# A graph-attention and mixture kernel: the column of a block's maxima in PSUM, and its shift formed from the positive part of a sum

## The chip, the cores and the metric

The kernel runs on one core of one Trainium2 chip. The metric is the device time of one execution in microseconds (us), lower is better. The median of 3 runs of the kernel before is 2444.87 us.

## What is computed

The reference adds a two-layer graph attention network and then a soft mixture of 64 experts to 1250 rows of 768 features, each behind a layer norm. The change touches the first attention layer alone (8 heads of 96 features):

```python
h = (x @ W).reshape(n, heads, out_c)
al_s = jnp.einsum('nhc,hc->nh', h, a_src)
al_d = jnp.einsum('nhc,hc->nh', h, a_dst)
e = jax.nn.leaky_relu(al_s[src] + al_d[dst], NEG_SLOPE)     # NEG_SLOPE = 0.2
m = jax.ops.segment_max(e, dst, num_segments=n)
ex = jnp.exp(e - m[dst])
z = jax.ops.segment_sum(ex, dst, num_segments=n)
alpha = ex / (z[dst] + 1e-16)
out = jax.ops.segment_sum(h[src] * alpha[:, :, None], dst, num_segments=n)
```

For a target node let M be the largest `al_s` over its incoming edges and a its own `al_d`. The leaky rectifier grows with its argument, so m = leaky(M + a), and the kernel needs the shift 0.2 a - leaky(M + a) for every target node and head.

## The kernel before

The edges are counted into a dense matrix of 1250 x 1250 counts (lines 901 to 967), and both attention layers are computed as dense passes over it. The first layer runs in 16 blocks (`NBLK`): 8 heads times two halves of 625 target nodes. A block goes through 10 tiles of 125 source nodes, so that there are 160 units. For each unit:

- ScalarE computes the positive part of 0.8 (al_s + al_d) into one of 4 buffers `RL` (`upper`, L648);
- GpSimd adds the block's row of shifts, held on every partition in `R2B`, to that buffer (`add`, L529);
- ScalarE takes the exponential into one of two PSUM buffers `XB` (`exponential`, L657); it may not start before VectorE is done with the unit two earlier;
- VectorE multiplies by the counts into one of 3 buffers `PR` (`weighted`, L1033);
- TensorE multiplies by the features and sums over the block (`gather`, L1406).

Ahead of it VectorE makes the shifts of a later block: `running_max` (L988, L992, L995) goes through 10 tiles for the masked maxima, TensorE turns them (L1387), and `shifts` (lines 997 to 1005), called by `columns`, forms a column of 125 x 5 shifts in four small operations. Each of them waits for the one before it through a semaphore (`c.step`). `columns` also takes the reciprocal of an earlier block's sums (L1012). TensorE turns the column into rows (L1412), VectorE copies them (`row_out`, L1024), and a DMA writes them to DRAM and two others read them back spread over the partitions (`spread_rows`): the shifts into `R2B`, the reciprocals into `RZB`, with which GpSimd scales a finished block (`scaled`, L535). The rest of a finished block is done by ScalarE (L664, L672, L674) and VectorE (L1042, `elu`).

The order of VectorE's work is written out by hand in lines 1044 to 1072: within block b, `columns(b + 2)` stands behind the unit with k = 6 and ahead of the one with k = 7, so each engine finds these four operations between two `weighted` units. VectorE works strictly in that order. In memory, `MCOL`, `TCOL`, `XCOL` and `COLS` are small SBUF tiles of 125 partitions; `ps` is the PSUM of 8 banks, of which banks 0 and 1 hold the running maxima, the turned maxima, `ZCOL` and `ROWP` in turn.

Behind the first layer follow the second (until about 823 us), the logits, and the experts, whose weights of 1536 KB are fetched 384 times. The first of these fetches waits for the last product of the second attention layer (`fetch`, `o2_psum`).

Of the kernel before, what the change touches and what calls it, by code (L numbers as in the profile page):

```python
# [16 lines left out]
NP = 125  # L17
# [14 lines left out]
SLOPE = 0.2  # L32
# [19 lines left out]
HT = NT // 2  # L52
# [43 lines left out]
def gnn_ffn(nc, x, src, dst, W1, a_src1, a_dst1, b1, W2, a_src2, a_dst2, b2,  # L96
            phi, ln_g, ln_b, w1, fb1, w2, fb2, out):
    with ExitStack() as ctx:
        WORDS = 53200
        arena = ctx.enter_context(nc.sbuf_tensor("arena", [128, WORDS], F32))  # L100
        ps = ctx.enter_context(nc.psum_tensor("ps", [128, 8, 512], F32))
# [4 lines left out]
        def at(off, *shape, parts=128, dtype=F32):  # L106

            n = 1
            for s in shape:
                n *= s  # L110
            size = 2 if dtype in (BF16, F16, U16) else 4
            words = (n * size + 3) // 4
            assert off + words <= WORDS, (off, words)
            v = arena[0:parts, off:off + words]
            if dtype != F32:
                v = v.bitcast(dtype)
            v = v[:, 0:n]
            if len(shape) == 2:
                v = v.rearrange("p (a b) -> p a b", b=shape[1])
            elif len(shape) == 3:  # L120
                v = v.rearrange("p (a b c) -> p a b c", b=shape[1], c=shape[2])
            elif len(shape) == 4:
                v = v.rearrange("p (a b c d) -> p a b c d", b=shape[1], c=shape[2], d=shape[3])
            return v
# [37 lines left out]
        SM = WK + 8599  # L162
# [2 lines left out]
        ALSC = at(SM + 208, NT, HEADS, parts=NP)  # L165
        ALSU = at(SM + 288, NT, HEADS, parts=NP)
        ALSL = at(SM + 368, NT, HEADS, parts=NP)
        MCOL = at(SM + 448, HT, parts=NP)
        TCOL = at(SM + 454, HT, parts=NP)
        XCOL = at(SM + 460, HT, parts=NP)  # L170
        COLS = at(SM + 466, 2, HT, parts=NP)
# [125 lines left out]
        XB = [ps[0:NP, 2 + 2 * s:4 + 2 * s, 0:HS2] for s in range(2)]  # L297
        OUTB = ps[0:HC + 1, 6:8, 0:HS2]
        ZCOL = ps[0:NP, 1, 128:128 + HT]
        ROWP = ps[0:2 * HT, 1, 256:256 + NP]  # L300
        ROWP2 = [ps[0:NT, 1 - q, 256:256 + NP] for q in range(2)]

        def PST(k, n, bank):

            v = ps[:, bank:min(bank + 3, 8), :].rearrange("p a (b n) -> p (a b) n", n=128)
            return v[:, k:k + n, 0:NP]
# [541 lines left out]
        def _(dve):  # L848
            v = nc.vector
            c = Chain(dve, dve_c)  # L850
# [52 lines left out]
            c = Chain(dve, count_c)  # L903
# [64 lines left out]
            c = Chain(dve, attend_c)  # L968
# [28 lines left out]
            def shifts(b):  # L997

                hf, h = b // HEADS, b % HEADS
                al = ALDC[:, HT * hf:HT * hf + HT, h]  # L1000
                dve.wait_ge(maxT_psum, b + 1)
                c.step(v.tensor_reduce(MCOL, PST(0, HT, 0)[0:NP], AX_X, ALU.max))
                c.step(v.scalar_tensor_tensor(out=TCOL, in0=MCOL, scalar=1.0, in1=al, op0=ALU.mult, op1=ALU.add))
                c.step(v.scalar_tensor_tensor(out=XCOL, in0=TCOL, scalar=SLOPE, in1=TCOL, op0=ALU.mult, op1=ALU.max))
                return v.scalar_tensor_tensor(out=COLS[:, 0, :], in0=al, scalar=SLOPE, in1=XCOL, op0=ALU.mult, op1=ALU.subtract)

            def columns(m):

                last = None
                if m >= 3:  # L1010
                    dve.wait_ge(z_psum, m - 2)
                    last = v.reciprocal(COLS[:, 1, :], ZCOL)  # L1012
                if m < NBLK:
                    if last is not None:
                        c.step(last)
                    last = shifts(m)
                last.then_inc(cols_ready, 1)

            def row_out(m):

                dve.wait_ge(row_psum, m + 1)
                if m >= 2:
                    dve.wait_ge(row_saved, 16 * m - 16)
                v.tensor_copy(ROWT[m % 2], ROWP).then_inc(row_ready, 1)  # L1024

# [73 lines left out]
            for n in range(NUNIT2):  # L1099
                u, k, base = NUNIT + n, n // 2, half(n % 2)  # L1100
                dve.wait_ge(e_ready, u + 1)
                if n % 2:
                    dve.wait_ge(p_ready, u)
                v.scalar_tensor_tensor(out=two(P2[k][:, base:base + HSP]), in0=XB[u % 2], scalar=1.0, in1=two(CNT3[:, k, base:base + HSP]),
                                       op0=ALU.min, op1=ALU.mult).then_inc(p_ready, 1)
# [188 lines left out]
        def _(pe):  # L1294
# [95 lines left out]
            def turn_z(b):  # L1390
# [3 lines left out]
                for j in range(HT):  # L1394
                    a = NP * j + b // HEADS
                    last = m.transpose(ZCOL[:, j:j + 1], OR[b % 3][0:1, a:a + NP], IDENT[0:1, 0:1])
                last.then_inc(z_psum, 1)
# [11 lines left out]
            def turn_rows(n):  # L1409

                pe.wait_ge(cols_ready, n + 1)
                m.transpose(ROWP, COLS.rearrange("p a j -> p (a j)"), IDENT[0:NP, 0:NP]).then_inc(row_psum, 1)  # L1412

# [308 lines left out]
```

## Time and profile before

| | us |
|---|---|
| runs of the kernel before | 2450.56, 2444.87, 2444.51 |
| their median | 2444.87 |
| profiled execution, its own time | 2448.32 |
| its span, first to last instruction | 2446.4 |
| stretch of the 14 blocks whose `columns` run beside GpSimd's additions | 262 to 552 |
| stretch in which the expert weights stream | 1005 to 2446 |
| busy in the whole span: TensorE / VectorE / ScalarE / GpSimd | 1794.9 / 810.8 / 495.0 / 333.7 |

The profile names the engines PE (TensorE), DVE (VectorE), ACT (ScalarE), POOL (GpSimd) and SP. `arena` is the one SBUF allocation, `ps` the PSUM; `arena<-ps,arena` reads as output, then inputs. L1003 is line 1003 of the kernel. A row's duration includes any time for which the instruction, already issued, is held up inside the engine. Matmul ends are modelled, and the spans on POOL are rough.

### The profile page before, as it was taken

The page shows a single profiled execution, that of the slowest core. Times are in us where ns is not written, and L with a number is a line of the kernel's source. Part 1 is how long each engine was busy: PE and PEld are TensorE (multiplying, and loading weights), DVE is VectorE, ACT ScalarE, POOL GpSimd, SP SyncE. Part 2 cuts the span into 40 slices and gives each one's busy share as a digit, 9 for nine tenths or more (in the row PEclk, how much of TensorE's full clock was granted, in tenths as well). Part 3 has the DMA queues.
Part 4 walks back from the last instruction along what each step waited for, and adds up shares of the span by engine and source line. Part 5 has one row for each costly group of instructions (what it writes and reads, how often), then busy time and mean ns, then how long its engine had stood idle before and what let it go on. Part 6 is the DMA issues. An engine that isn't in the chain of part 4 may idle for free.

```text
span 2446.4 us, 22990 instructions
## 1 busy us (share of the span) xinstructions
PE 1794.9 (73%) x9066; PEld 803.0 (33%) x9066; DVE 810.8 (33%) x1357; ACT 495.0 (20%) x705; POOL 333.7 (14%) x263
## 2 busy tenths in 40 slices
PE   4896577779999888767777676666667766665666
PEld 4554334445656444322222222222122222221122
DVE  4888999995324222210110110112111111100102
ACT  1122578886511022110010010010010010000000
POOL 1111577775430000000000000000000000000000
PEclk8998788889999999888888888888898889887988
DMA  6000211121050300499999999999999999999997
GB/s 159 1 0 11 76 55 51 49 58 49 28 127 1 155 0 0 176 424 424 425 423 425 425 422 425 425 424 425 425 414 425 425 424 425 425 423 425 425 414 308
DMA packets 125183, 649.58 MB, mean 266 GB/s; under 512 B 9832, under 2 KB 12916, under 8 KB 125087
## 3 DMA queue, kind: packets, MB, share of 16 engines
q1 hardware_dynamic: 123431, 645.87, 65.2%
q10 hardware_dynamic: 1656, 2.37, 0.4%
q8 instruction: 68, 1.11, 0.2%
q14 instruction: 28, 0.23, 0.0%
HBM read 640.37 MB, written 3.98 MB: 263 GB/s over the span
## 4 chain that ended last, share of the span: by engine, by line
DMA 45%; PE 29%; DVE 6%; ACT 5%; issue 3%; SPq 1%; POOL 1%; DVEq 0%; ACTq 0%
DMA arena<-in_L_ffn_w_dram 43%; PE ps L1682 6%; PE ps L1495 5%; PE ps L1650 5%; PE ps L1545 4%; PE ps L1457 2%; PE ps L1406 2%; ACT ps L657 2%; DVE arena L1033 1%; DMA arena<-row_dram 1%; ACT arena L648 1%; SPq L470 1%; PE ps L1573 1%; DVE ps L992 1%; PE ps L1610 1%
## 5 line engine op out<-in xcount | busy, mean ns | idle before, releaser
L1650 PE MATMUL ps<-arena 128*32 128x512 f32 x2304 | 346.8, 747 | 231.8 <-DMA arena<-in_L_ffn_w_dram 229.6
L1682 PE MATMUL ps<-arena 128*32 128x384 f32 x3072 | 358.7, 623 | 184.8 <-DMA arena<-in_L_ffn_w_dram 184.8
L1261 DVE SCALAR_TENSOR_TENSOR arena<-ps,arena 125x384 f32<-125x384 f32 x160 | 98.8, 618 | 509.1 <-PE ps L1610 506.9
L1406 PE MATMUL ps<-arena 125*97 125x313 f32 x640 | 227.2, 501 | 53.4 <-DVE arena L1033 47.3
L1682 PEld LDWEIGHTS ps<-arena 128*32 128x32 f32 x3072 | 108.7, 132 | 418.4 <-DMA arena<-in_L_ffn_w_dram 236.7
L529 POOL TENSOR_TENSOR arena<-arena 125x626 f32<-125x626 f32 x160 | 221.8, 1408 | 65.0 <-ACT arena L648 46.5
L1650 PEld LDWEIGHTS ps<-arena 128*32 128x32 f32 x2304 | 77.2, 128 | 453.0 <-DMA arena<-in_L_ffn_w_dram 261.6
L571 POOL COPY arena<-arena 128x384 f32<-128x384 f32 x14 | 6.7, 506 | 1175.6 <-PE ps L1650 1046.8
L1206 DVE RECIPROCAL arena<-ps 128x1 f32<-128x1 f32 x8 | 1.3, 168 | 491.2 <-PE ps L1573 491.2
L1406 PEld LDWEIGHTS ps<-arena 125*97 125x97 f32 x640 | 112.2, 189 | 154.0 <-DVE arena L1033 65.9
L657 ACT ACTIVATE ps<-arena 125x626 f32<-125x626 f32 x160 | 124.2, 777 | 70.7 <-DVE arena L1033 51.7
L1033 DVE SCALAR_TENSOR_TENSOR arena<-ps,arena 125x626 f32<-125x626 f32 x160 | 128.1, 802 | 30.0 <-ACT ps L657 30.0
L1495 PE MATMUL ps<-arena 125*125 125x384 f32 (+1 forms) x400 | 130.4, 486 | 0.8 <-ACT arena L680 0.8
L648 ACT ACTIVATE arena<-arena 125x626 f32<-125x626 f32 x160 | 128.3, 803 | 5.7 <-DMA arena<-al_dram 5.7
L1573 PE MATMUL ps<-arena 125*128 125x384 f32 (+1 forms) x320 | 126.7, 523 | 2.6 <-DVE arena L1188 2.6
L1610 PE MATMUL ps<-arena 128*125 128x384 f32 x320 | 124.1, 515 | 1.1 <-issue 1.1
L799 ACT ACTIVATE arena<-arena 128x1 f32<-128x1 f32 x8 | 1.6, 203 | 563.0 <-DVE arena L1214 563.0
L992 DVE SCALAR_TENSOR_TENSOR ps<-arena,ps 125x626 f32<-125x626 bf16 x128 | 111.0, 867 | 2.2
L1545 PE MATMUL ps<-arena 128*125 128x512 f32 x240 | 111.5, 624 | 0.0
L924 DVE TENSOR_SCALAR arena<-arena 125x400 f16<-125x400 f16 x320 | 87.9, 346 | 17.5 <-PE ps L1351 17.5
L1495 PEld LDWEIGHTS ps<-arena 125*125 125x125 f32 x400 | 74.2, 187 | 54.3 <-ACT arena L680 1.4
L1573 PEld LDWEIGHTS ps<-arena 125*128 125x128 f32 x320 | 57.9, 200 | 93.6 <-issue 71.2
(222 smaller groups left out, 1579.9 us busy)
## 6 DMA issues: line engine op xcount, KB each, us to landing
arena<-in_L_ffn_w_dram SPq DMA_DIRECT2D x384, 1536.0 KB, 15.8
arena<-in_x_dram SPq DMA_DIRECT2D x2, 3360.0 KB
arena<-al_dram SPq DMA_DIRECT2D x16, 313.0 KB, 4.0
arena<-row_dram SPq DMA_DIRECT2D x16, 312.5 KB, 3.9
arena<-row_dram SPq DMA_DIRECT2D x16, 273.4 KB, 4.4
out_dram<-arena SPq DMA_DIRECT2D x5, 672.0 KB
arena<-in_L_ffn_phi_dram SPq DMA_DIRECT2D x1, 3072.0 KB, 29.3
arena<-in_L_gnn_W_dram ACTq DMA_DIRECT2D x6, 384.0 KB, 11.3
```

The costliest lines, as they stand in the source:

```text
L529: g.tensor_tensor(RL[u % 4], RL[u % 4], R2B[b % 3][0:NP, :], ALU.add).then_inc(summed, 1)
L648: a.activation(RL[u % 4], ADB[b % 2][0:NP, :], ACT.Relu, scale=1 - SLOPE, bias=ALSU[:, k, h:h + 1]).then_inc(upper_ready, 1)
L657: a.activation(XB[u % 2], two(RL[u % 4]), ACT.Exp, bias=ALSL[:, k, h:h + 1]).then_inc(e_ready, 1)
L992: v.scalar_tensor_tensor(out=MAXB, in0=edges, scalar=al, in1=MAXB, op0=ALU.add, op1=ALU.max).then_inc(max_step, 1)
L1033: v.scalar_tensor_tensor(out=two(PR[u % 3]), in0=XB[u % 2], scalar=1.0, in1=two(CNT3[:, k, base:base + HSP]), op0=ALU.min, op1=ALU.mult).t ...
L1406: last = m.matmul(OUTB[:, f, :], H1[:, k, b % HEADS, :], PR[u % 3][:, HS2 * f:HS2 * f + HS2], start=(k == 0), stop=(k == NT - 1))
L1495: last = m.matmul(ps[0:NP, 4 + 2 * s + f, 0:HALF + f], P2[k][:, NP * i:NP * i + NP], H2[:, k, f * HALF:f * HALF + HALF + f], start=(k == 0 ...
L1545: last = m.matmul(ps[0:NP, 2 + 2 * (i % 2) + f, :], XCT[i % 2][:, k, :], PHT[:, k, 512 * f:512 * f + 512], start=(k == 0), stop=(k == KD - 1))
L1573: last = m.matmul(ps[:, b + f, 0:HALF + f], DC[:, k, :], X2[:, k, f * HALF:f * HALF + HALF + f], start=(k == 0), stop=(k == NT - 1))
L1610: m.matmul(ps[0:NP, 5 + q % NPB, 0:HALF], CTC[:, NP * i:NP * i + NP], YS[e % 4][:, f * HALF:f * HALF + HALF], start=True, stop=True).then_ ...
L1650: last = m.matmul(ps[32 * q:32 * q + 32, j, :], XGS[:, k, q, PSLOT * b:PSLOT * b + 32], RG[slot][:, q, 512 * j:512 * j + 512], start=(u == ...
L1682: last = m.matmul(ps[32 * q:32 * q + 32, 3 + f, 0:HALF], HTS[:, 2 * k + j, q, PSLOT * b:PSLOT * b + 32], RG[slot][:, q, D * j + HALF * f:D ...
```

## The change

`MCOL`, the column of maxima, moves from SBUF to PSUM (bank 1, columns 136 to 140). The third operation of `shifts` becomes a one-input operation that yields -0.8 max(T, 0), with T = M + a, and the fourth takes the maxima in place of `al`: -0.2 M - 0.8 max(T, 0), which equals 0.2 a - leaky(T) since leaky(T) = 0.2 T + 0.8 max(T, 0). The number of operations and their order stay as they are, and so do those of the other engines.

```diff
-        MCOL = at(SM + 448, HT, parts=NP)
...
         ZCOL = ps[0:NP, 1, 128:128 + HT]
+        MCOL = ps[0:NP, 1, 136:136 + HT]
...
                 c.step(v.tensor_reduce(MCOL, PST(0, HT, 0)[0:NP], AX_X, ALU.max))
                 c.step(v.scalar_tensor_tensor(out=TCOL, in0=MCOL, scalar=1.0, in1=al, op0=ALU.mult, op1=ALU.add))
-                c.step(v.scalar_tensor_tensor(out=XCOL, in0=TCOL, scalar=SLOPE, in1=TCOL, op0=ALU.mult, op1=ALU.max))
-                return v.scalar_tensor_tensor(out=COLS[:, 0, :], in0=al, scalar=SLOPE, in1=XCOL, op0=ALU.mult, op1=ALU.subtract)
+                c.step(v.tensor_scalar(XCOL, TCOL, 0.0, SLOPE - 1, ALU.max, ALU.mult))
+                return v.scalar_tensor_tensor(out=COLS[:, 0, :], in0=MCOL, scalar=-SLOPE, in1=XCOL, op0=ALU.mult, op1=ALU.add)
```

On VectorE, at every one of the 16 places where `shifts` runs, the four rows read so before (-) and now (+):

```order
-L1002 TENSOR_REDUCE arena<-ps 125x5
-L1003 SCALAR_TENSOR_TENSOR arena<-arena 125x5
-L1004 SCALAR_TENSOR_TENSOR arena<-arena 125x5
-L1005 SCALAR_TENSOR_TENSOR arena<-arena 125x5
+L1002 TENSOR_REDUCE ps<-ps 125x5
+L1003 SCALAR_TENSOR_TENSOR arena<-ps,arena 125x5
+L1004 TENSOR_SCALAR arena<-arena 125x5
+L1005 SCALAR_TENSOR_TENSOR arena<-ps,arena 125x5
```

Nothing moved; where three operations took all their inputs from SBUF, two of them now take one input from PSUM, and the one between them has a single input.

## Rows read from the trace of the kernel before

**Rows 1.** Busy time by stretch: PE, PEld, DVE, ACT, POOL busy (count), PE clock, DMA.
```profile
262.00:552.00 290.00, 217.82 (x701) 117.20 (x702) 273.36 (x371) 230.40 (x313) 205.91 (x149) 0.86 0.20 59
...
1005.00:2446.00 1441.00, 981.17 (x6228) 325.10 (x6226) 190.81 (x271) 87.31 (x88) 6.70 (x14) 0.85 1.00 416
```

**Rows 2.** Groups of DVE from 262 to 552: busy us, mean ns, idle before.
```profile
L1033 DVE SCALAR_TENSOR_TENSOR arena<-ps,arena 125x626 f32<-125x626 f32 x139 | 111.2, 801 | 13.0 <-ACT ps L657 13.0
L992 DVE SCALAR_TENSOR_TENSOR ps<-arena,ps 125x626 f32<-125x626 bf16 x110 | 95.3, 866 | 1.0
...
L1005 DVE SCALAR_TENSOR_TENSOR arena<-arena 125x5 f32<-125x5 f32 x14 | 14.0, 1002 | 0.5
L1004 DVE SCALAR_TENSOR_TENSOR arena<-arena 125x5 f32<-125x5 f32 x14 | 12.9, 918 | 0.5
L995 DVE SCALAR_TENSOR_TENSOR arena<-arena,ps 125x626 f32<-125x626 bf16 x14 | 12.0, 854 | 0.0
...
L1002 DVE TENSOR_REDUCE arena<-ps 125x5 f32<-125x625 f32 x14 | 11.3, 810 | 0.4
L1003 DVE SCALAR_TENSOR_TENSOR arena<-arena 125x5 f32<-125x5 f32 x14 | 7.0, 501 | 0.5
...
L1012 DVE RECIPROCAL arena<-ps 125x5 f32<-125x5 f32 x13 | 2.4, 183 | 0.4 <-PE ps L1396 0.4
```

**Rows 3.** Timeline of DVE in a later block, at 398 us.
```profile
398.06 0.81 DVE L1002 TENSOR_REDUCE arena<-ps 125x5 f32<-125x625 f32 x1
398.90 0.54 DVE L1003 SCALAR_TENSOR_TENSOR arena<-arena 125x5 f32<-125x5 f32 x1
399.48 1.43 DVE L1004 SCALAR_TENSOR_TENSOR arena<-arena 125x5 f32<-125x5 f32 x1
400.94 1.21 DVE L1005 SCALAR_TENSOR_TENSOR arena<-arena 125x5 f32<-125x5 f32 x1
402.07 0.80 DVE L1033 SCALAR_TENSOR_TENSOR arena<-ps,arena 125x626 f32<-125x626 f32 x1
```

**Rows 4.** Timeline of POOL beside it, one addition at a time.
```profile
397.91 1.51 POOL L529 TENSOR_TENSOR arena<-arena 125x626 f32<-125x626 f32 x1
...
399.38 1.50 POOL L529 TENSOR_TENSOR arena<-arena 125x626 f32<-125x626 f32 x1
```

**Rows 5.** One line each over the whole span: ns min/median/max, first and last start us.
```profile
L1033 DVE SCALAR_TENSOR_TENSOR arena<-ps,arena x160: 786/802/812, 263.7 to 587.9; 125x626 f32<-125x626 f32 x160
...
L1005 DVE SCALAR_TENSOR_TENSOR arena<-arena x16: 164/1146/1514, 245.4 to 549.0; 125x5 f32<-125x5 f32 x16
```

**Rows 6.** Chain of waits that ended last, around the same block: start us, us, what.
```profile
398.90 0.55 DVE arena L1003
...
399.48 1.44 DVE arena L1004
...
407.52 1.80 PE ps L1406 x4
```

**Rows 7.** Timeline of ACT and of the POOL run beside that block, idle time in brackets.
```profile
396.49 5.65 POOL L529 TENSOR_TENSOR arena<-arena 125x626 f32<-125x626 f32 x4 [0.47 <-ACT arena L648]
...
399.86 0.80 ACT L648 ACTIVATE arena<-arena 125x626 f32<-125x626 f32 x1
402.96 0.79 ACT L657 ACTIVATE ps<-arena 125x626 f32<-125x626 f32 x1 [2.31 <-DVE arena L1033]
```

**Rows 8.** One-input DVE lines beside POOL work: L924, 102 to 106, then L974 and L975.
```profile
L924 DVE TENSOR_SCALAR arena<-arena x8: 311/318/1609, 102.5 to 105.4; 125x400 f16<-125x400 f16 x8
...
103.46 1.68 POOL L516 TENSOR_TENSOR arena<-arena 128x768 f32<-128x768 f32 x1 [37.87 <-ACT arena L620]
...
231.78 1.91 POOL L521 MEMSET arena<- 128x626 f32 x2 [20.72 <-DMA al_dram<-arena]
...
232.32 0.19 DVE L974 TENSOR_SCALAR arena<-arena 125x80 f32<-125x80 f32 x1
232.55 0.58 DVE L975 TENSOR_SCALAR arena<-arena 125x80 f32<-125x80 f32 x1
```

## The prediction

> **What bounds the kernel now.** I first cut the span by stretch. In the 290 us from 262 to 552, VectorE is busy for 273.36 us; ScalarE comes next with 230.40, then TensorE with 217.82 and GpSimd with 205.91 [rows 1]. So VectorE sets the pace there, 94% busy. From 1005 us on, the DMA engines are busy throughout at 416 GB/s [rows 1]: that stretch has a length of its own, and since its first fetch waits for the end of the attention layers, a time won in attention moves it whole to the left.
>
> Next come VectorE's groups in that stretch [rows 2]. The odd ones are L1003, L1004 and L1005: 125x5 elements, yet 501, 918 and 1002 ns in the mean over 14 blocks. The same kind of operation takes 164 ns at the least and 1514 ns at the most [rows 5], whereas `weighted`, with 626 elements, takes 786 to 812 ns in all of its 160 executions [rows 5]. So what stretches the small ones is no matter of size.
>
> The timelines side by side tell what it is. In the block at 398 us, L1003 starts at 398.90 and ends at 399.44; GpSimd's addition that began at 397.91 ends at 399.42. L1004 starts at 399.48 and ends at 400.91; the next addition runs from 399.38 to 400.88 [rows 3, 4]. Each small operation ends when a GpSimd addition ends: it is held up for the addition then in flight. L1033 runs beside the same additions and is never held up. The difference that the rows show between the two is their inputs: L1033 has one input in PSUM, the three small ones have both in SBUF. GpSimd's additions come in runs, four in 5.65 us [rows 7], so that an operation that has waited out one addition can meet the next.
>
> Last, the chain of waits goes through L1003 and L1004 with their whole length [rows 6]. It passes through these lines in all 14 blocks, of which this is one.
>
> **The change part by part.** In each contended block the three operations take 501 + 918 + 1002 = 2421 ns.
>
> *L1002* now writes PSUM. The nearest pair of rows is L992, which writes PSUM, at 866 and L995, the same operation into SBUF, at 854 [rows 2]: plus 12 ns.
>
> *L1003* and *L1005* now read one input from PSUM. If that frees them as it frees L1033, they take what L1012 takes, the one 125x5 operation that reads PSUM: 183 ns in the mean [rows 2], 19 above the 164 of an unhindered small one [rows 5]. The bounds are 164 and their means of before (501, 1002), which would mean that PSUM frees them of nothing. I take 183, since L1033 is unhindered 160 times.
>
> *L1004* keeps its input and output in SBUF, but has one input instead of two. The trace has no such operation of this size beside an addition, so its bounds are 164, unhindered, and a whole addition, 1.43 us as in this block [rows 3]. Two one-input rows come near it. L924 takes 318 ns as a rule and 1609 once, when the addition at 103.46 ran; L975 takes 0.58 us beside a GpSimd memset where L974, of the same shape, takes 0.19 [rows 8]. So one-input operations within SBUF are held up too, and I take it that L1004 will be. But for how long? It now starts where an unhindered L1003 ends, 0.84 + 0.18 + 0.03 = 1.05 us after the start of L1002, and the addition that then runs is the one that L1003 waits out today. It ends where L1003 ends today, 501 ns after L1003's start in the mean. That leaves 501 - 183 - 30 = 288 ns for L1004.
>
> The Trainium skill (VectorE: DVE Perf Modes, What auto-detection actually checks) has a single-source operation within SBUF take both ports if the outermost sizes of source and destination are both even or equal. The Trainium skill (SBUF — State Buffer, Who interferes with whom) adds that such a form contends with GpSimd. Here both sizes are 5, so by this rule L1004 is held up; without it, it would take 164 ns and the sum below would be 1.7 us larger. The rows settle only the larger shapes.
>
> The Trainium skill (VectorE: DVE Perf Modes, The TRN2 errata) also speaks against the change: it gives a fixed 120 cycles with a PSUM source and 58 with an SBUF source, an estimate of 65 ns more for each of L1003 and L1005 at its 0.96 GHz. By that page the sum would be about 1.5 us smaller. The row of L1012 shows 19 ns, so the row is taken.
>
> The sum per contended block: 12 + 183 + 288 + 183 = 666 ns against 2421, so 1.755 us less, and 14 times that is 24.6 us. In the first two blocks nothing is held up, so the change costs 12 + 2 x 19 = 50 ns each, 0.1 us. That is 24.5 us less on VectorE.
>
> Does it reach the end? Work done before the column is ready moves as little as ScalarE, GpSimd and the DMAs let it. Behind the column, everything is counted from its end: the row copy, the DMA of the row, GpSimd's scaling, the products and the outputs of TensorE [rows 6] all start earlier by the same amount, so their slack against VectorE stays. What does not move is what ran beside the stall. In the block at 398, ScalarE had run ahead, finished L648 at 400.66 and then sat idle for 2.31 us until L1033 was done [rows 7]. With the column ready some 2.5 us earlier, L1033 would end about 400.4, and ScalarE could start L657 only at about 400.6: a quarter of a us late, which VectorE doesn't feel since it needs that result two units later. That cover gone, it would be GpSimd's additions that are late next. I allow 0.5 us in all for it.
>
> So 24 us less: 2448.3 - 24 = 2424.3 us for the profiled execution. It stands 3.4 us above the median shown; on that the forecast is 2444.87 - 24 = **2421 us**. With L1004 unhindered and every other cost at its lower end it is 2418; some 3 us on either side go to TensorE's clock, whose mean grant is 0.86 in the first layer and which need not fall the same way.
>
> **The rivals.** (1) *L1004 waits out a whole addition in each block.* It starts about where additions change over: at 398 us it would start at 399.11 and the change-over is at 399.4. If the additions shift by 0.3 us it meets a fresh one and takes some 1.21 us, as L1005 does there [rows 3]. Then a block has 12 + 183 + 1210 + 183 = 1588 ns, and the gain is 0.83 x 14 = 11.7 us: 2433. For it: the means of L1004 and L1005 today are this. Against it: GpSimd's additions follow ScalarE, and ScalarE also paces the unit ahead of the column, so their distance is nearly fixed.
>
> (2) *Another loop holds the stage.* ScalarE is busy for 230.40 of 290 us [rows 1], and its waits for TensorE and GpSimd come on top. If half of the gain turns into new waits of L1033 for the exponential, of which it has 13.0 us already [rows 2], it is 2433 too. Against it: 265 us would still be left for 230 of ScalarE's work.
>
> (3) *A PSUM operand frees nothing*, and L1003 and L1005 go on waiting: then the change does nothing, 2445. Against it stand the 160 executions of L1033.
>
> (4) *Slower: L1004 is not let in between two additions.* A one-input form might need the whole path to SBUF free, and get it only when a run of additions is over. The run that began at 396.49 ends at 402.14 [rows 7], 4.08 us after the start of L1002; L1005 would then end 4.3 us after it, while today it ends 4.09 after it in this block and, with 0.84 + 2.42 + 0.06, 3.3 in the mean. That is 1 us more in each of 14 blocks: 2445 + 14 = 2459. It decides once L1004 takes more than 288 + 1755 = 2043 ns. Against it: L924 was let in again after one addition (1609 = 318 + 1291), though that addition stood alone.
>
> **How the numbers follow.** The forecast gets 0.74, (1) 0.10, (2) 0.06, (3) 0.05 and (4) 0.05. The range runs from 2415, the lower end with 3 us of clock, to 2434, which takes in (1) and (2). Outside are (3), (4) and what I haven't thought of. About 0.3%, or 7.3 us, is what a measurement of this kernel can tell from no change. Faster by more than that: the forecast, (1) and half of (2), with 0.02 taken off for the clock, 0.85. Within it: (3), the other half of (2) and that 0.02: 0.10. Slower: 0.05.
>
> **What would show it.** In the profile after, L1003 and L1005 should have means of about 180 ns with a maximum below 210; L1004 should lie near 0.3 us in the mean, and in no block above 0.5. L1002 should stay within 20 ns of 810. The stretch of the 14 blocks should be 24 us shorter, with VectorE still the busiest engine and the waits of L1033 for ScalarE about as they are. I am wrong if L1003 or L1005 show waits (3), if L1004 has a mean above 1 us (1) or 2 us (4), or if the three shrink as said and the stretch doesn't (2).

## The result and the profile after

The change takes the median from 2447.16 us to 2437.19 us (15 runs of each, 2443.55 to 2457.84 and 2433.65 to 2442.28): a ratio of 0.9956, 95% interval 0.9947 to 0.9965. It is faster, but by 10 us where the forecast was 24, and the time lies above the forecast range of 2415 to 2434. The profiled execution of the kernel after took 2441.66 us with a span of 2439.7.

VectorE's groups from 262 to 552 us in the kernel after, to hold against [rows 2] (busy us, mean ns, idle before and what ended it):

```profile
L1033 DVE SCALAR_TENSOR_TENSOR arena<-ps,arena 125x626 f32<-125x626 f32 x144 | 115.6, 804 | 18.3 <-ACT ps L657 16.7 <-PE ps L1406 1.6
...
L1004 DVE TENSOR_SCALAR arena<-arena 125x5 f32<-125x5 f32 x14 | 12.7, 908 | 0.5
L1002 DVE TENSOR_REDUCE ps<-ps 125x5 f32<-125x625 f32 x14 | 11.4, 816 | 0.9 <-PE ps L1387 0.2 <-DVE arena L1012 0.2
...
L1012 DVE RECIPROCAL arena<-ps 125x5 f32<-125x5 f32 x13 | 2.5, 192 | 5.5 <-PE ps L1396 5.5
L1005 DVE SCALAR_TENSOR_TENSOR arena<-ps,arena 125x5 f32<-125x5 f32 x14 | 2.3, 163 | 0.5
L1003 DVE SCALAR_TENSOR_TENSOR arena<-ps,arena 125x5 f32<-125x5 f32 x14 | 2.3, 162 | 0.5
```

L1003 and L1005 are free, as forecast: 162 and 163 ns instead of 501 and 1002. L1002 costs 6 ns more. Two rows are not as forecast. L1004 still takes 908 ns, where 288 stood in the sum. And L1012, the reciprocal ahead of the column, has a wait of 5.5 us for TensorE's turn (transposition) of the sums (L1396), where it had 0.4. L1033 waits for TensorE as well, by 1.6 us.

The same two things show in the 13 distances from the first contended L1002 to the last, in the kernel before and then after (columns as in [rows 1]):

```profile
272.63:547.59 274.96, 207.13 (x667) 110.75 (x666) 258.46 (x350) 218.73 (x298) 195.85 (x143) 0.86 0.18 53
```

```profile
268.90:532.48 263.58, 202.87 (x665) 112.96 (x664) 243.91 (x349) 220.50 (x298) 196.16 (x143) 0.86 0.19 55
```

The stretch is 11.4 us shorter, where 13 x 1.755 = 22.8 were forecast. VectorE's busy time fell by 14.6 us and its idle time rose by 3.2. The idle time ahead of L1033 in the two stretches, before and then after:

```profile
L1033 DVE SCALAR_TENSOR_TENSOR arena<-ps,arena 125x626 f32<-125x626 f32 x131 | 104.9, 802 | 13.0 <-ACT ps L657 13.0
```

```profile
L1033 DVE SCALAR_TENSOR_TENSOR arena<-ps,arena 125x626 f32<-125x626 f32 x130 | 104.5, 804 | 10.8 <-ACT ps L657 9.1 <-PE ps L1406 1.6
```

So VectorE's waits for ScalarE fell, from 13.0 to 9.1 us (the 16.7 above hold units behind the last column, too), and those for TensorE rose from 0.4 to 5.5 + 1.6 = 7.1. TensorE's mean clock is the same, 0.86. The mean does not tell where in a block the low clock lies, and that is what moved.

First the column at 388 us, in the timeline of the kernel after:

```profile
386.82 5.65 POOL L529 TENSOR_TENSOR arena<-arena 125x626 f32<-125x626 f32 x4 [0.76 <-ACT arena L648]
...
387.45 0.81 DVE L1033 SCALAR_TENSOR_TENSOR arena<-ps,arena 125x626 f32<-125x626 f32 x1 [0.80 <-PE ps L1406]
...
388.65 0.19 DVE L1012 RECIPROCAL arena<-ps 125x5 f32<-125x5 f32 x1 [0.39 <-PE ps L1396]
...
388.88 0.82 DVE L1002 TENSOR_REDUCE ps<-ps 125x5 f32<-125x625 f32 x1
...
389.73 0.16 DVE L1003 SCALAR_TENSOR_TENSOR arena<-ps,arena 125x5 f32<-125x5 f32 x1
389.92 1.32 DVE L1004 TENSOR_SCALAR arena<-arena 125x5 f32<-125x5 f32 x1
...
391.28 0.16 DVE L1005 SCALAR_TENSOR_TENSOR arena<-ps,arena 125x5 f32<-125x5 f32 x1
```

L1033 waits for TensorE's `gather` to give back a `PR` buffer, then L1012 waits for the turned sums. So L1002 starts 388.88 - 386.82 = 2.06 us after the start of GpSimd's run of additions, and L1004 takes 1.32 us. In [rows 3, 7] L1002 starts 398.06 - 396.49 = 1.57 us after that start. TensorE's timeline of the same block tells why it is late:

```profile
375.92 1.30 PE L1406 MATMUL ps<-arena 125*97 125x313 f32 x4 [1.28 <-DVE arena L1033]
...
379.32 8.12 PE L1406 MATMUL ps<-arena 125*97 125x313 f32 x20 [2.11 <-DVE arena L1033]
387.27 0.71 PE L1387 MATMUL ps<-arena 125*125 125x125 f32 x5
387.91 0.70 PE L1396 MATMUL ps<-arena 1*125 1x1 f32 x5
```

After idle times of 1.28 and 2.11 us it works through the next block's first five units without a pause, and goes straight on to the two turns, which come late. Its granted clock within them, then from the first unit to the end of the turns:

```profile
379.50:384.50 5.00, 5.00 (x10) 2.76 (x11) 5.00 (x8) 5.00 (x8) 5.00 (x4) 0.50 0.00 0
379.32:388.61 9.29, 9.29 (x31) 5.82 (x31) 8.14 (x11) 9.26 (x13) 8.40 (x7) 0.71 0.00 0
```

The same five units and turns in the kernel before, ahead of the column at 398 us, took 8.35 us:

```profile
388.57:396.92 8.35, 8.34 (x31) 5.23 (x31) 7.31 (x10) 7.77 (x11) 7.88 (x7) 0.83 0.00 1
```

0.50 is the lower level, 1.2 GHz. In that block of the kernel before, TensorE's longest idle time lay beside the stalled column, and the lower level followed there:

```profile
402.21 0.37 PE L1412 MATMUL ps<-arena 125*10 125x125 f32 x1 [2.93 <-DVE arena L1005]
402.93 6.38 PE L1406 MATMUL ps<-arena 125*97 125x313 f32 x12 [0.35 <-DVE arena L1033]
```

```profile
402.00:408.00 6.00, 5.34 (x10) 2.55 (x11) 5.96 (x9) 3.49 (x5) 1.64 (x2) 0.50 0.36 99
411.00:419.00 8.00, 7.28 (x29) 3.89 (x29) 7.24 (x10) 7.97 (x12) 6.84 (x6) 1.00 0.00 1
```

There it hit sparse units behind the column (ScalarE is busy 3.49 of 6 us), and from 411 on, ahead of the next column, the clock was 1.00. With the stall gone, TensorE idles for 0.61 us ahead of L1412 at 391.50 instead of 2.93, and most of the low clock now falls into the dense units ahead of the next column (ScalarE busy throughout).

No single block shows this by itself, as the kernel before has some low clock ahead of most columns, too. Taken over the 13 stretches from a block's first unit to the end of its turn of the sums, the mean granted clock fell from 0.84 to 0.74: worked out from it, 63 us at the lower level instead of 35, out of 75 us between the first and the last contended column in both kernels. The waits go with it. In the kernel after, ten of these stretches have a clock of 0.69 to 0.72, and L1012 waits behind each; two have 0.80 and 1.00, and it doesn't. The remaining one, at 287 us, waits by 0.35 us as the same block does in the kernel before, and so has a reason of its own. In the kernel before only one stretch fell as low (0.71, ahead of the column at 505 us; L1012 was 0.03 us late there).

In the 13 blocks that have an L1012, the two rows go together. In 11 of them L1012 waits for L1396, by 0.35 to 0.74 us, and L1004 then takes 0.68 to 1.32 us. In the other two L1012 does not wait, and L1004 takes 0.35 and 0.17. One of these two, at 409 us:

```profile
407.73 5.76 POOL L529 TENSOR_TENSOR arena<-arena 125x626 f32<-125x626 f32 x4 [1.33 <-ACT arena L648]
...
408.36 0.81 DVE L1033 SCALAR_TENSOR_TENSOR arena<-ps,arena 125x626 f32<-125x626 f32 x1 [0.81 <-ACT ps L657]
...
409.31 0.82 DVE L1002 TENSOR_REDUCE ps<-ps 125x5 f32<-125x625 f32 x1
...
410.35 0.17 DVE L1004 TENSOR_SCALAR arena<-arena 125x5 f32<-125x5 f32 x1
```

Here ScalarE paces the unit ahead of the column, as the prediction took it to be everywhere; L1002 starts 1.58 us behind the run, and L1004 is let through. Worked out in this way for all contended blocks, L1002 starts 1.57 us behind the start of the run in 11 of 14 blocks of the kernel before. In the kernel after it is 1.58 in the two blocks without a wait and 2.02 to 2.59 in the eleven with one. The additions of a run follow each other every 1.41 us (four in 5.65), and L1004 starts 1.04 us after L1002: at 1.57 + 1.04 = 2.61 us into the run it has 0.21 us to wait until the second addition is done at 2.82, at 2.06 + 1.04 = 3.10 it has 1.13 until the third is.

### The profile page after: what moved, and what is told of

Same layout as the page of the kernel before. It is cut to its first block, busy times and chain, and to the rows that moved or that the text cites. A ratio compares the mean times of both kernels' runs of the same rounds, so it can differ in the third digit from the quotient of the medians.

```text
span 2439.7 us, 22990 instructions
## 1 busy us (share of the span) xinstructions
PE 1792.2 (73%) x9066; PEld 806.0 (33%) x9066; DVE 795.6 (33%) x1357; ACT 496.7 (20%) x705; POOL 333.3 (14%) x263
## 4 chain that ended last, share of the span: by engine, by line
DMA 44%; PE 34%; DVE 7%; issue 3%; ACT 2%; SPq 1%; POOL 0%; DVEq 0%; ACTq 0%
DMA arena<-in_L_ffn_w_dram 44%; PE ps L1682 6%; PE ps L1495 5%; PE ps L1406 5%; PE ps L1650 5%; PE ps L1545 5%; PE ps L1457 2%; DVE ps L992 2%; DVE arena L1033 1%; SPq L470 1%; PE ps L1573 1%; PE ps L1610 1%; PE ps L1421 1%; PE ps L1674 1%; DVE arena L1042 1%
## 5 line engine op out<-in xcount | busy, mean ns | idle before, releaser
L1033 DVE SCALAR_TENSOR_TENSOR arena<-ps,arena 125x626 f32<-125x626 f32 x160 | 128.3, 804 | 28.6 <-ACT ps L657 26.9
L924 DVE TENSOR_SCALAR arena<-arena 125x400 f16<-125x400 f16 x320 | 87.3, 345 | 18.5 <-PE ps L1351 18.5
L1610 PEld LDWEIGHTS ps<-arena 128*125 128x125 f32 x320 | 57.2, 198 | 94.5 <-issue 72.4
```

The lines of the kernel that those rows point to most:

```text
L1033: v.scalar_tensor_tensor(out=two(PR[u % 3]), in0=XB[u % 2], scalar=1.0, in1=two(CNT3[:, k, base:base + HSP]), op0=ALU.min, op1=ALU.mult).t ...
L1610: m.matmul(ps[0:NP, 5 + q % NPB, 0:HALF], CTC[:, NP * i:NP * i + NP], YS[e % 4][:, f * HALF:f * HALF + HALF], start=True, stop=True).then_ ...
```

## The experiments

Each ratio is to the kernel before on the same chip. Where 13 or 7 products of an identity matrix are added to a block, they write PSUM columns that nothing reads. Some of the differences between medians below are between runs on different chips. By the ratios, the change gains 10.8 us on the kernel before, e1 12 more than the change and e4 7.6 more, where the medians have 14.4 and 10.2; the intervals of both lie below that of the change.

| | median us (runs) | ratio, 95% interval | L1004, mean ns |
|---|---|---|---|
| after | 2437.19 (15) | 0.9956, 0.9947 to 0.9965 | 908 |
| e1: after, the sum in PSUM too | 2422.84 (6) | 0.9907, 0.9890 to 0.9924 | 164 |
| e2: the formula alone | 2448.04 (12) | 1.0012, 1.0000 to 1.0024 | 850 |
| e3: the column alone | 2436.66 (12) | 0.9963, 0.9951 to 0.9976 | 569 |
| e4: after, 13 products | 2427.04 (6) | 0.9925, 0.9909 to 0.9941 | 380 |
| e5: e1, 13 products | 2425.32 (5) | 0.9911, 0.9897 to 0.9924 | 165 |
| e6: before, 27 products | 2468.50 (6) | 1.0084, 1.0071 to 1.0097 | 979 |
| e7: after, 7 products | 2431.52 (6) | 0.9939, 0.9924 to 0.9954 | 468 |
| e8: formula, product in PSUM | 2435.08 (6) | 0.9952, 0.9938 to 0.9966 | 166 |
| e9: before, 13 products | 2453.98 (12) | 1.0026, 1.0015 to 1.0037 | 901 |
| e10: e3, 13 products | 2438.73 (7) | 0.9965, 0.9953 to 0.9978 | 417 |
| e11: e4, 7 more ahead of L1396 | 2441.45 (11) | 0.9980, 0.9971 to 0.9990 | 517 |
| e12: e5, 7 more ahead of L1396 | 2436.83 (5) | 0.9957, 0.9944 to 0.9971 | 164 |

### e1: the sum in PSUM too

L1004 reads its one input from PSUM.

```diff
-        TCOL = at(SM + 454, HT, parts=NP)
+        TCOL = ps[0:NP, 1, 144:144 + HT]
```

> The change, and TCOL (the sum M + a) in PSUM as well, so that L1004 too has its input in PSUM. Theory A (an operation is held up for GpSimd's addition if all its inputs lie in SBUF, and TensorE rather than VectorE now sets the pace of a block): L1004 falls from 908 ns to 160 to 190 in every block, the four operations end 1.4 us after the start of L1002 in all 16 blocks, VectorE has 10 us less to do, and of that only 0 to 4 us arrive: 2433 to 2437 us, since in the trace of the change blocks with a short group (1.41 us, then 20.18 to the next) are hardly shorter than those with a long one (2.56, then 20.43). Rival B (VectorE still sets the pace): all 10 us arrive, 2427. Rival C (what holds L1004 is not its input but its output in SBUF): L1004 stays near 0.9 us and the time at 2437.

The time fell by 14 us against the change, to 2422.84, more than even rival B expected, so the theory that TensorE paces the stage, and that little of L1004's time would arrive, fell. L1004 in the window from 262 to 552 (ns min/median/max):

```profile
L1004 DVE TENSOR_SCALAR arena<-ps x14: 164/164/166, 272.9 to 525.8; 125x5 f32<-125x5 f32 x14
```

Held up in none of 14 blocks, with TensorE's mean clock at 0.87. The 13 distances take 252.97 us, 10.6 less than in the change; L1012's wait falls from 5.5 to 3.0 us.

### e2 and e3: the two parts alone

e2 has the last two operations of the new formula and the maxima in SBUF; e3 moves `MCOL` and keeps the old formula:

```diff
# e2
-                c.step(v.scalar_tensor_tensor(out=XCOL, in0=TCOL, scalar=SLOPE, in1=TCOL, op0=ALU.mult, op1=ALU.max))
-                return v.scalar_tensor_tensor(out=COLS[:, 0, :], in0=al, scalar=SLOPE, in1=XCOL, op0=ALU.mult, op1=ALU.subtract)
+                c.step(v.tensor_scalar(XCOL, TCOL, 0.0, SLOPE - 1, ALU.max, ALU.mult))
+                return v.scalar_tensor_tensor(out=COLS[:, 0, :], in0=MCOL, scalar=-SLOPE, in1=XCOL, op0=ALU.mult, op1=ALU.add)
# e3
-        MCOL = at(SM + 448, HT, parts=NP)
+        MCOL = ps[0:NP, 1, 136:136 + HT]
```

> The new formula with MCOL left in SBUF: L1003 and L1005 have two SBUF inputs, L1004 one. Theory A: all three are held up by additions as before, so the four end 3.0 to 3.6 us after the start of L1002 in the mean, and the time is that of the kernel before, 2445 to 2449. Rival (the one-input form of L1004 is itself what saves time): L1004 near 170 ns and 2440 or less.

> MCOL in PSUM with the old formula: only L1003 has an input in PSUM; L1004 and L1005 read SBUF alone. Theory A: L1003 near 161 ns; L1004 takes over the wait for the addition in flight, L1005 for the next one or slips in between, so that little is won: the group ends 2.6 to 3.3 us after the start of L1002 and the time is 2443 to 2447. Rival (the waits add up independently): L1003's 340 ns x 14 = 4.7 us arrive, and if additions fall otherwise as well up to 8, 2439 to 2442.

The formula alone is worth nothing (1.0012), as expected: its L1004 has one input, but is held up all the same, and L1003 and L1005 have both in SBUF. The column alone missed both expectations: at 2436.66 it is faster than either, and worth as much as the whole change (0.9963 against 0.9956), although its L1005 still has both inputs in SBUF and takes 730 ns in the mean. So freeing L1005 by the formula bought nothing in the change; what that depends on is told by e10.

### e4: the change with TensorE kept busy

Seven products stand ahead of a block's first `gather` and six ahead of its last, where TensorE idled for 2.11 and 1.28 us.

```diff
+            def idle(n):
+                for _ in range(n):
+                    m.matmul(ps[0:NP, 6, 320:448], IDENT[0:NP, 0:NP], IDENT[0:NP, :], start=False, stop=False, skip_group_check=True)
...
                     pe.wait_ge(o_ready, b)
+                    idle(7)
+                if k == NT - 1:
+                    idle(6)
```

> The change, and 13 small products of the identity per block on TensorE, in its two longest idle stretches of a block (ahead of the last gather of a block, and ahead of the first of the next), into PSUM columns that nothing reads. Theory A (a part of the gain is lost because TensorE's stretch at 0.5 of its clock, which stood beside the column before, now stands where units come every 1.5 us, so that it falls behind with the turned maxima and sums): the granted clock stays near 1.0 in that stretch, the waits of L1012 for L1396 fall from 5.5 us to under 1, and the time falls by 4 to 6 us against the change, to 2431 to 2433. Rival D (the clock costs nothing there, and the rest of the gain is lost to ScalarE or the row DMA): 2437 as with the change, or up to 5 us more for the added products.

2427.04 us, 10 less than the change and 4 below the bottom of what theory A expected, by more work for TensorE. The 13 distances of e4, by engine:

```profile
270.09:521.88 251.79, 216.39 (x1004) 134.36 (x1003) 237.53 (x350) 218.57 (x297) 195.31 (x143) 1.00 0.19 58
```

The granted clock is 1.00, the higher level, throughout, and the stretch is 251.79 us: 23.2 less than before, where 22.8 were forecast. A block of it (POOL's line starts with the run):

```profile
384.33 5.64 POOL L529 TENSOR_TENSOR arena<-arena 125x626 f32<-125x626 f32 x4 [0.92 <-ACT arena L648]
...
384.96 0.81 DVE L1033 SCALAR_TENSOR_TENSOR arena<-ps,arena 125x626 f32<-125x626 f32 x1 [0.81 <-ACT ps L657]
385.69 0.18 DVE L1012 RECIPROCAL arena<-ps 125x5 f32<-125x5 f32 x1
385.90 0.82 DVE L1002 TENSOR_REDUCE ps<-ps 125x5 f32<-125x625 f32 x1
386.75 0.16 DVE L1003 SCALAR_TENSOR_TENSOR arena<-ps,arena 125x5 f32<-125x5 f32 x1
386.95 0.34 DVE L1004 TENSOR_SCALAR arena<-arena 125x5 f32<-125x5 f32 x1
387.32 0.16 DVE L1005 SCALAR_TENSOR_TENSOR arena<-ps,arena 125x5 f32<-125x5 f32 x1
```

This is the block that the prediction described: L1002 starts 1.57 us behind the run, as in the kernel before, and L1004 waits out the rest of one addition, 0.34 us here and 0.17 to 0.34 in the last twelve blocks (285 ns in the mean), whose L1002 starts at 1.57 or 1.58 in each. Only the first two have more, 1.23 and 0.67.

### e5: both remedies

The edits of e1 and e4 together.

```diff
+        TCOL = ps[0:NP, 1, 144:144 + HT]
...
+                    idle(7)
...
+                    idle(6)
```

> The sum in PSUM as in the first run, and the 13 small products per block as in the run with TensorE kept busy. Theory A2 (two things kept the change from its forecast, L1004's wait and TensorE's stretch at 0.5 of its clock in the dense part; both gone, VectorE alone sets the pace): L1004 160 to 170 ns in every block, about 19.35 to 19.5 us from block to block, 2417 to 2423. Rival (the two are one and the same, since with TensorE at full clock L1004 waits only 0.17 to 0.34 us): no better than the better of the two alone, 2422 to 2427.

2425.32, no better than either alone. So the two remedies, worth 14.4 and 10.2 us by the medians, do not add up: they take away one and the same loss. A small part of what e5 frees goes into L1042 (`elu`, both inputs in SBUF), which takes 16.9 us over the 13 distances, against 14.1 in the change:

```profile
L1042 DVE SCALAR_TENSOR_TENSOR arena<-arena 97x626 f32<-97x626 f32 x11 | 16.9, 1539 | 0.0
```

### e6 and e9: the kernel before with TensorE kept busy

e6 puts 14 more products ahead of the row turn; e9 has the 13 of e4 alone.

```diff
# both, in gather
+                    idle(7)
...
+                    idle(6)
# e6 alone
                     if k == HT + 1:
+                        idle(14)
                         turn_rows(b + 2)
```

> The kernel before, with the 13 small products per block and 14 more ahead of the turn of the column, where its TensorE stands idle for up to 2.9 us beside the held-up column. Theory A2 (before the change VectorE's held-up column sets the pace and TensorE's stretch at 0.5 lies where it has slack): the granted clock of the stretch from 270 to 550 us rises from 0.86 to above 0.95, L1003 to L1005 keep their means (0.5, 0.9, 1.0 us), and the time falls by 0 to 4 us, to 2443 to 2447. Rival (a full clock is worth 10 us in this stage whatever the column does): 2437 or less.

> The kernel before with the same 13 small products per block as the changed kernel got, and none beside the column. Theory A3 (what the products win is won through the change: with TensorE at full clock the column starts at a fixed distance from GpSimd's additions, so that L1004 meets only the end of one; before the change the three operations wait for two or three additions whatever the clock): L1003, L1004 and L1005 keep means of 0.5, 0.9 and 1.0 us, and the time stays within 4 us of before, 2443 to 2451. Rival (the products are worth 10 us to any kernel with this stage): 2435 to 2439.

e6 missed: 2468.50, slower by 21 us at a clock of 1.00. Its extra products stand in the way of the turn of the column wherever the column is short (the one that ends at 424.14 us waits until 425.99), and a block takes 21.9 us in the mean where the kernel before has 274.96 / 13 = 21.15. It is no control. e9 is one, and it missed too: 2453.98, 6 us slower than the kernel before and 3 above the top of what was expected, with a clock of 0.95 and means of 601, 901 and 832 ns for L1003 to L1005. So products that keep the clock up gain nothing where the column is still held up; the 10 us of e4 come only with the change.

### e7: only the seven products ahead of the first gather

```diff
...
+                    idle(7)
...
```

> The change, with only the 7 small products ahead of the first gather of a block. It tells which idle stretch brings on the low clock. Theory A2 says only that the time goes with the clock: if the granted clock of the 14 blocks is as with 13 products, 2425 to 2429; if it is as with the change alone (0.86), 2435 to 2439; in between if the stretch at 0.5 gets shorter.

2431.52, between the change and e4, with a clock of 0.92 from 280 to 540 us and 468 ns for L1004. VectorE's rows from 262 to 552 us (L1412 is `gather` in this kernel):

```profile
L1033 DVE SCALAR_TENSOR_TENSOR arena<-ps,arena 125x626 f32<-125x626 f32 x149 | 119.4, 803 | 24.5 <-ACT ps L657 19.0 <-PE ps L1412 5.5
...
L1012 DVE RECIPROCAL arena<-ps 125x5 f32<-125x5 f32 x14 | 2.6, 184 | 0.7 <-PE ps L1396 0.7
```

These seven are enough to bring the turned sums in time: L1012's wait falls from 5.5 to 0.7 us, and L1004 takes 0.17 to 0.34 us in 11 of 14 blocks. What is left are 5.5 us in which L1033 waits for `gather`. The time is 4.5 us above that of e4, but the intervals of the two overlap, so what the other six are worth is not settled.

### e8: which end of a one-input operation matters

The new formula with the maxima and the sum in SBUF, and the product in PSUM.

```diff
-        XCOL = at(SM + 460, HT, parts=NP)
+        XCOL = ps[0:NP, 1, 152:152 + HT]
```

> The new formula with MCOL in SBUF and XCOL in PSUM: L1003 has two SBUF inputs, L1004 one SBUF input and its output in PSUM, L1005 one input of each. Theory A (as first put: any operation whose inputs all lie in SBUF is held up): L1004 is held up as in the change, up to 1.2 to 1.4 us. Theory A' (one input is held up only if the output lies in SBUF too, as L988, which goes from SBUF to PSUM beside the same additions and keeps to 0.87 us): L1004 stays at 165 to 190 ns in all blocks, and the four operations end 1.5 to 1.9 us after the start of L1002; the time then lies near that of the run with the sum in PSUM, 2423 to 2433.

L1004 in e8, which reads SBUF and writes PSUM, and then in e2, where the same operation stays within SBUF:

```profile
L1004 DVE TENSOR_SCALAR ps<-arena x14: 166/166/167, 270.5 to 527.1; 125x5 f32<-125x5 f32 x14
```

```profile
L1004 DVE TENSOR_SCALAR arena<-arena x14: 171/1222/1455, 272.0 to 548.9; 125x5 f32<-125x5 f32 x14
```

With its output in PSUM it is held up in no block, with both ends in SBUF in 8 of 14. L1003, two inputs in SBUF, still takes 500 ns in the mean. The time, 2435.08, is 2 us above what was expected.

### e10: the column alone with TensorE kept busy

e3 with the 13 products of e4.

```diff
+        MCOL = ps[0:NP, 1, 136:136 + HT]
...
+                    idle(7)
...
+                    idle(6)
```

> MCOL in PSUM with the old formula, and the 13 products. Theory A3: with TensorE at full clock L1004 waits 0.17 to 0.34 us, but L1005, with both inputs in SBUF, then meets the next addition, 1.2 to 1.4 us in two blocks of three, so the group ends 2.3 to 2.7 us after the start of L1002 and the time is 8 to 12 us above that of the full change with the products (2427): 2434 to 2439. Rival (the new formula buys nothing, as the runs without the products have it: 2436.7 and 2437.2): the same as the full change with the products, 2425 to 2429.

2438.73, as expected, against 2427.04 for e4: with TensorE in time the formula is worth 11.7 us, while without (e3 against the change) it is worth nothing. L1003 to L1005 take 162, 417 and 900 ns. The products alone give e3 nothing.

### e11 and e12: the lateness put back at full clock

Seven more products ahead of the turn of the sums, in e4 and in e5.

```diff
                         if b >= 1:
+                            idle(7)
                             turn_z(b - 1)
```

> The kernel of e4 (the change, TensorE kept busy by 13 products a block) with 7 more such products ahead of the turn of the sums (L1396). In e4 that turn ends at 385.19 us and L1012 starts at 385.69 without a wait; 7 products at 0.128 us (14 rows in 1.79 us) put 0.90 us in front of it, so that L1012 should wait some 0.4 us in each block, at a granted clock that stays at 1.00. Theory A, that the column's lateness against GpSimd's run of additions is what stretches L1004, whatever the clock: the mean of L1004 rises from 380 to 0.8 to 1.2 us and the time from 2427 to 2434 to 2441, as in the change itself. Theory B, that the clock is what costs in its own right and L1004's stretch has another cause: L1004 stays below 0.5 us, and the time rises by the wait alone, at most 0.44 x 13 = 5.7 us, to 2433 at most.

> The kernel of e5 (the change, the sum in PSUM too, 13 products a block) with the same 7 products ahead of the turn of the sums. L1004 reads PSUM here, so that no addition can hold it: it stays at 164 ns. The lateness then costs its own wait alone: theory A expects 0 to 6 us above e5 (2425 to 2431) and at least 5 us less than in the kernel with the sum in SBUF. Theory B expects the same time as there, within 3 us.

The seven products take 1.70 us, not the 0.90 of the expectation: 14 rows of the trace are seven products. So L1012 waits for about 1 us in most blocks and not 0.4. Both times missed: e11 lies just above theory A's range and far above B's, and e12 is 11.5 us above e5 where 0 to 6 were expected, and 4.6 below e11 where at least 5 were. VectorE's rows of e11, then of e12, from 262 to 552 us:

```profile
L1004 DVE TENSOR_SCALAR arena<-arena 125x5 f32<-125x5 f32 x14 | 7.2, 517 | 0.5
L1012 DVE RECIPROCAL arena<-ps 125x5 f32<-125x5 f32 x13 | 2.5, 193 | 11.5 <-PE ps L1396 11.5
```

```profile
L1012 DVE RECIPROCAL arena<-ps 125x5 f32<-125x5 f32 x14 | 2.7, 192 | 10.6 <-PE ps L1396 10.6
...
L1004 DVE TENSOR_SCALAR arena<-ps 125x5 f32<-125x5 f32 x14 | 2.3, 164 | 0.5
```

At a clock of 1.00 in both, the time rises by 14.4 us over e4 and by 11.5 over e5. The wait itself arrives whole: 11.5 - 0.4 = 11.1 us in e11, 10.6 - 0.3 = 10.3 in e12. Between the two lie 4.6 us, about the (517 - 164) x 14 = 4.9 that L1004 is longer; without the lateness, e4 and e5 are 1.7 apart. Against theory B (the clock costs in its own right) stands that L1004 is longer behind a late column at a clock of 1.00 too, and that e9 and e10 gained nothing from a high clock. So A holds for the lateness, but its size for L1004, 0.8 to 1.2 us, missed: with a wait of a whole us the column starts 2.65 us behind the run in most blocks, nearer to the end of the third addition, and L1004 takes 0.25 to 0.78 us there. In the one block where L1012 waited by 0.54 us, as in the change, L1002 starts at 2.21 and L1004 takes 0.95. So most of what e11 loses is the wait itself, twice as long as in the change; L1004 adds (517 - 380) x 14 = 1.9 us.

## Why the prediction was wrong

**L1002, L1003, L1005: right.** An operation with one input in PSUM is held up in none of these runs; all three rows stand within 21 ns of the sum, on the lower side. The 19 ns that I added for a PSUM operand aren't there: 162 and 163 ns, against 164 for an unhindered one in SBUF [rows 5]. The Trainium skill (VectorE: DVE Perf Modes, The TRN2 errata) gives 120 cycles against 58, an estimate of 65 ns more; the rows don't bear that out at 125x5.

**L1004 is held up, right; for 288 ns, wrong.** That term failed. It measured 908, (908 - 288) x 13 = 8.1 us over the 13 distances. What it rested on was the sentence that ScalarE also paces the unit ahead of the column, so that its distance to GpSimd's additions is nearly fixed. In 11 of the 13 blocks that have an L1012 the column waits for TensorE, starts 0.4 to 1.0 us later in GpSimd's run, and L1004 meets an addition with more of its time to go. With TensorE in time (e4) the mean is 380, and 285 in the last twelve blocks, so the working of the 288 was right for a column that is not late.

**That behind the column all starts earlier, so that the slack stays: wrong.** L1012 had waited for 0.4 us in all; now it waits 5.5. The prediction looked at ScalarE's and GpSimd's cover and not at TensorE's, although the stall was also TensorE's idle time. Without it, more of the low clock lies in the dense units just ahead of the next column, where the grant fell from 0.84 to 0.74. I had allowed 3 us for the clock and thought of its mean, which indeed stayed at 0.86; its place cost more. Of the 22.8 us forecast for the 13 distances 8.1 went to L1004 and 3.2 to idle time, and 11.4 were left; e4, with the clock at 1.00, has 23.2.

**The rivals.** Rival (1) named the right operation and nearly the right time (2433), but as a small drift, with a chance of 0.10, and with the reason against it that fell. Rival (2) is half true: TensorE takes up part of the gain, not ScalarE, whose share of VectorE's waits fell by 3.9 us. (3) and (4) did not occur.

**What is shown and what is not.** Shown by runs: that freeing L1004 (e1) or keeping TensorE busy (e4) gives back 14 and 10 us of the median; that both are one loss (e5); that filling the 2.11 us ahead of a block's first `gather` is enough to have the turned sums in time (e7); that late turned sums cost time at full clock too (e11, e12), there by the wait itself above all. Read from the traces, and not tried by itself: that it is the missing stall that put more of the low clock ahead of the column. The profiled execution gained only 6.7 us, less than the median's 10 and than the 11.4 of its 13 distances: from the last column to the second layer's first operation it took 53.6 us against 48.5. That stretch lies between 48.5 and 54.0 in all profiles but that of e6 (62.4), with the column in PSUM and without (53.8 in e2), so the change need not be its cause. Why it varies stays open.

The lowest median is e1's, 2422.84 us, 0.9907 of the kernel before: each of the column's small operations has an input in PSUM, and none is held up. The intervals don't tell it from e5 and e4.

## What to carry to other kernels

A stall on the pacing engine is also idle time of the engines behind it; before counting its length as gain, look at what each of them does in it, TensorE's clock included, and where that idle time goes when the stall is gone. Where an operation's length is the rest of another engine's operation, a shift of half a us between them can decide between 0.2 and 1.3 us: better to take the operand out of the shared place (here one more small column in PSUM, 14 us) than to count on the distance. Price an added filler by its rows in the trace one by one, as one product may be two rows.

## What the runs showed of the hardware

- A one-input operation of 125x5 on VectorE is held up by a GpSimd addition only if both its ends are in SBUF: up to 1455 ns in e2 and 1324 in the change; with the input in PSUM 164 to 166 ns (e1), with the output there 166 to 167 (e8). By the rule that the prediction cited, the Trainium skill's VectorE: DVE Perf Modes (What auto-detection actually checks), the pair of ports is taken if a single source and the destination are both in SBUF with outermost sizes both even or equal; the runs agree, for an odd and equal size of 5.
- More work made the kernel faster: 13 products a block that nobody reads, 10 us.
- The same mean granted clock, 0.86, stood in two kernels whose low stretches lay differently: over the dense units ahead of the columns it was 0.84 in one and 0.74 in the other, and VectorE's waits for the turned sums were 0.4 and 5.5 us.
